# The load of the next tile's fields moves from SyncE's queue to ScalarE's

## What was changed

The issue of the load is taken out of SyncE's loop over chunks. ScalarE issues it on its own queue, behind its copy of flip 6, which belongs to step 5 of the tile. Before that it waits until VectorE has drained all steps of the tile before, which read the buffer that is loaded. Size, source, target and semaphore of the load stay.

```diff
+LOAD_AFTER = 6
...
                     sp.dma_start(out_rows[bass.ds(t * P, P), c * CHUNK * E:(c + 1) * CHUNK * E],
                                  staging[:, r * CHUNK * E:(r + 1) * CHUNK * E]).then_inc(stored[r], 16)
-                    if c == 1 and not last:
-
-                        sp.dma_start(x_sb[1 - buf][:, :],
-                                     x_rows[bass.ds((t + 1) * P, P), :]).then_inc(x_in[1 - buf], 16)
...
                     copy_left(t + following, m)
+                    if m == LOAD_AFTER and not last:
+                        if not first:
+
+                            act.wait_ge(drained, t * NSTEP)
+                        nc.scalar.dma_start(x_sb[1 - buf][:, :],
+                                            x_rows[bass.ds((t + 1) * P, P), :]).then_inc(x_in[1 - buf], 16)
                     if m % 2 == 1:
```

## The computation

```python
xi = x[:, IDX_I]
xj = x[:, IDX_J]
out = jnp.einsum('bpe,pfe->bpf', xi, W) * xj      # x: 2048 x 32 x 64, W: 496 x 64 x 64
```

## Baseline

| | before |
|---|---|
| three runs | 759.97, 760.01, 760.92 us (median 760.01) |
| span of the profiled execution | 760.0 us |
| PE matmul busy | 668.9 us (88%) |
| DVE (VectorE) busy | 645.2 us (85%) |
| ACT (ScalarE) busy | 248.5 us (33%) |
| POOL (GpSimd) busy | 174.1 us (23%) |
| DMA moved | 285.15 MB, mean 375 GB/s |
| chain that ended last | PE 44%, DVE 26%, DMA 19%, issue 9%, ACT 1% |

### Profiler output for the unedited kernel

One profiled execution on the slowest core, in us unless ns is written; L12 is line 12 of the kernel. 1 busy time (PEld: TensorE's weight loads), 2 busy tenths in 40 slices (PEclk: granted clock), 3 DMA queues, 4 the chain that ended last, 5 costly groups with the idle time before them and its releaser, 6 DMA issues.

```text
span 760.0 us, 12323 instructions
## 1 busy us (share of the span) xinstructions
PE 668.9 (88%) x3776; PEld 581.3 (76%) x3776; DVE 645.2 (85%) x815; ACT 248.5 (33%) x416; POOL 174.1 (23%) x147
## 2 busy tenths in 40 slices
PE   5777779979898998989899898989989898998995
PEld 4555668868787887878788787878878787887884
DVE  5999879978798987978899787989879787997996
ACT  7545323313232332323223232323323232332320
POOL 3312122312222231222223122222312222231220
PEclk9767899999999999999999999999999999999998
DMA  5798699999999999999999999999999999999998
GB/s 200 285 367 280 264 337 404 343 418 378 376 419 359 426 338 426 388 383 414 349 426 349 423 387 378 419 356 426 340 422 391 383 420 349 426 347 425 401 416 368
DMA packets 41566, 285.15 MB, mean 375 GB/s; under 512 B 4624, under 2 KB 4752, under 8 KB 39632
## 3 DMA queue, kind: packets, MB, share of 16 engines
q1 hardware_dynamic: 39744, 278.41, 91.3%
q0 software_dynamic: 1808, 6.55, 2.9%
HBM read 24.90 MB, written 260.05 MB: 375 GB/s over the span
## 4 chain that ended last, share of the span: by engine, by line
PE 44%; DVE 26%; DMA 19%; issue 9%; ACT 1%; DVEq 0%; SPq 0%
PE products L349 36%; DVE staging L389 22%; DMA out<-staging 19%; PE flip_bank L326 8%; DVE w_parts L374 4%; ACT w_parts L277 1%; DMA w_raw<-w 0%; DVEq L385 0%; ACT left L268 0%; SPq L213 0%; ACT x_high L263 0%; SPq L202 0%
## 5 line engine op out<-in xcount | busy, mean ns | idle before, releaser
L389 DVE TENSOR_TENSOR staging<-products,x_sb 128x640 f32<-128x640 f32 (+15 forms) x784 | 604.0, 827 | 100.0 <-DMA out<-staging 50.5
L349 PE MATMUL products<-w_parts,left 128*128 128x512 f32 (+7 forms) x2752 | 606.0, 366 | 79.0 <-DVE staging L389 67.6
L349 PEld LDWEIGHTS products<-w_parts,left 128*128 128x128 f32 x2752 | 469.8, 199 | 159.6 <-DVE staging L389 55.3
L268 ACT CAST left<-flip_bank 128x512 fp32r<-128x512 f32 x256 | 150.3, 587 | 490.9 <-PE flip_bank L326 490.8
L235 POOL TENSOR_TENSOR x_low<-x_sb,x_high 128x512 f32<-128x512 f32 x128 | 166.2, 1299 | 513.4 <-ACT x_high L263 513.4
L326 PE MATMUL flip_bank<-ident,x_high 128*128 128x128 f32 x512 | 105.9, 290 | 5.4 <-POOL x_low L235 5.4
L326 PE MATMUL flip_bank<-ident,x_low 128*128 128x128 f32 x512 | 104.0, 287 | 0.0
L263 ACT CAST x_high<-x_sb 128x512 fp32r<-128x512 f32 x128 | 79.7, 623 | 1.3 <-DMA x_sb<-x 1.2
L326 PEld LDWEIGHTS flip_bank<-ident,x_high 128*128 128x128 f32 x512 | 66.6, 147 | 12.3 <-issue 5.4
L326 PEld LDWEIGHTS flip_bank<-ident,x_low 128*128 128x128 f32 x512 | 68.6, 149 | 0.0
L374 DVE TENSOR_TENSOR w_parts<-w_raw,w_parts 64x1024 fp32r<-64x1024 f32 x31 | 41.2, 1328 | 8.3 <-ACT w_parts L277 7.3
## 6 DMA issues: line engine op xcount, KB each, us to landing
out<-staging SPq DMA_DIRECT2D x256, 992.0 KB, 5.2
x_sb<-x SPq DMA_DIRECT2D x15, 1024.0 KB, 8.1
w_raw<-w POOLq DMA_DIRECT2D x12, 512.0 KB, 4.5
w_raw<-w SPq DMA_DIRECT2D x3, 512.0 KB, 6.3
x_sb<-x SPq DMA_DIRECT2D x1, 896.0 KB, 5.5
w_raw<-w POOLq DMA_DIRECT2D x1, 256.0 KB, 4.8
x_sb<-x SPq DMA_DIRECT2D x1, 128.0 KB, 2.4
```

Source lines behind the costliest of these rows:

```text
L268: nc.scalar.copy(left[:, m % LEFTS, :, :], flip_bank[m % 2][:, :, :]).then_inc(left_set, 1)
L349: done = nc.tensor.matmul(products[k % PSLOTS][:, place * E:(place + cut) * E], left[:, i // 2 % LEFTS, 2 * part + i % 2, :], w_parts[:, p ...
L389: done = nc.vector.tensor_tensor(staging[:, at * E:(at + n) * E], products[k % PSLOTS][:, place * E:(place + n) * E], x_sb[buf][:, j * E:( ...
```

## Measured

Change in run time: -3.2%.

The changed kernel takes 736.5 us (735.85 to 736.87) against 760.46 us of before in the same runs: a ratio of 0.9684, 95% interval 0.9664 to 0.9704.

The account below looks back on a forecast made before the run. TensorE and VectorE were taken to bound most of each tile, the DMA engines the stretch around the load. Of 50.5 us of VectorE's waits for stores, about 10 would return: 760 - 10 = 750 us, range 738 to 764.

Parts of the forecast that it names:

- Around the load the DMA engines set the pace, and it takes longer than its bytes need: At the next tile's field load, DMA engines bound the kernel; the load takes some 2.1 us beyond its bytes' 2.5 us.
- A fifth of the 50.5 us back, about 10 us, if reads and writes overlap a little: Of VectorE's 50.5 us of waits for stores over the run, about 10 us are won; the DMA work itself stays.
- On its own queue the load no longer stands whole ahead of the third store: On ScalarE's queue the load no longer precedes the third store whole; both transfers share the 16 engines; no separate size.
- Most of the wait moves to later stores: Since the DMA work stays, most of VectorE's 50.5 us wait for stores to free the staging ring moves to later stores.
- The load starts within a microsecond of its present place: ScalarE reaches the issue after flip 6, near step 5, so the load starts within about a microsecond of its present place.
- The way to the other side, stores delayed by the interleaving, 767 us: Load interleaved with two or three stores delays all; VectorE waits about 0.5 us more in 15 tiles; chance of slower 0.22.

## Afterwards

### Why the prediction was wrong

The kernel took 736.5 us where 750 were predicted, with 738 as the lower bound. The main cause: in the stores' own queue, the load's HBM reads stand eight in a row per DMA engine and take 447 ns each; in a queue of their own they take 316, so the load costs the DMA engines 2.49 us per tile instead of 3.60. With the load left in SyncE's queue, in one piece and in its place, but read from SBUF (which leaves out the fields of all tiles but the first), the kernel took 735.2 us: all of the gain, with only the HBM reads gone. Some 9 to 11 of the 24 us seem to come by way of TensorE's clock, which falls behind the long wait at the dear reads; the point on the clock says how far this is shown.

- **"Around the load the DMA engines set the pace, and it takes longer than its bytes need": right.** The excess was read from the rate as 2.1 us per load. The packets show 1.1 us (8 packets x (447 - 309) ns). The rest of the shortfall was not the load's own cost; stores of 587 and 636 ns, where 300 is usual, stand right ahead of it, and such of 587 still do after the change.
- **"A fifth of the 50.5 us back, about 10 us, if reads and writes overlap a little": this step failed, twice.** The sum left the DMA work of the load nearly as it was. First, that was too dear: the queue of its own took away nearly all of the excess, 15.8 us over 15 loads (53.7 to 37.9 us of the 16 engines' time). Second, VectorE's wait for stores was the wrong ruler. It fell only from 50.5 to 41.0 us, and when TensorE was kept busy through its wait it did not fall at all (51.3 us), yet the kernel became 11 us faster.
- **What the prediction left out: the clock.** The sum had no term for it. During the long wait TensorE was idle for 2.7 to 2.9 us per tile and came back at 1.2 GHz. With the load as before but the wait filled by repeated transposes, the clock stayed at 2.4 GHz from the third tile on and the kernel took 751.2 us against 762.3, 11 us less. A steady tile takes 44.46 us before, 43.70 with the wait filled, 42.58 after the change. The filled wait took 0.67 us of idle time from the DMA engines and left the load at 3.58 us; the change took 0.70 us of idle time and 1.11 us of the load. So over 13 steady tiles some 9 us of the gain are the idle time and some 14 the read packets. That the idle time is all the clock's is argued from the filled wait, not shown apart: with the load in two pieces it fell to 0.67 us although the clock still fell in 12 of 14 tiles.
- **"On its own queue the load no longer stands whole ahead of the third store": true, but not what counts.** With the load in two pieces in the stores' queue no store stood behind more than half of it, and the kernel took 764.3 us against 762.5, with packets at 498 ns. With eight pieces, one packet per engine between two stores, the packets took 310 ns in the same queue, and the kernel 745.1 us against 761.3; it stayed behind the change by 3.3 us in the first tile, where the fields came late, and by 0.40 us in each steady tile, most of it in stretched stores.
- **"Most of the wait moves to later stores": right.** 28 waits became 59, and their sum fell by a fifth, 9.5 us. It did not set the time.
- **"The load starts within a microsecond of its present place": right for the second load**, issued at 98.89 us instead of 99.13; the first, in the tile that prepares the weights, came at 23.62 instead of 26.80. With the load on GpSimd's queue, released with the second store, the kernel took 740.0 us, so the moment is not the cause.
- **The way to the other side, stores delayed by the interleaving, 767 us:** the stores did take longer to land, 6.2 instead of 5.2 us in the median, and VectorE's waits still fell. It did not come.

The Trainium skill, page "DMA: Bandwidth & Descriptors", section "Issuing engines are not separate DMA queues", says that issuing from several engines only saves the sequencer's time for the issue. Here the two differ: moving one issue of 0.35 us per tile won 3.2%, and the packets of the load became 29% shorter. The same page, section "Queues, rings and completion order", says that each DMA engine takes turns between the queues that have work for it, packet by packet. This trace agrees for the first reads: in 218 of 224 cases (14 loads behind the first, 16 engines) the first three alternate with stores, 309 ns and some 300 to 340. The page "TensorE: Matmul & The Clock Gate", section "HAM oscillation — how this bites in real kernels", describes a kernel whose clock drops when TensorE waits for DMA. The trace agrees, with 0.50 behind a wait of 2.7 us; here TensorE waits for VectorE, which waits for a store.

What stays open: why reads that follow each other in the stores' queue are slow, when the last four or five of a load on ScalarE's queue also followed each other and took 309 ns each. No run took the two apart. So it is shown that a row of HBM reads in the stores' queue is the cost, and not shown what makes it dear.

### What to carry to other kernels

Where one queue carries a stream of stores, try the loads in a queue of their own, and read the packets' durations by size and queue: a busy share of nine tenths hid packets here that took 447 ns where 309 would do. Add up load and stores, since what one packet saves another may pay. When a DMA wait stops TensorE, look at the granted clock behind the wait too: the wait can be paid a second time there, and that share does not stand under any wait for DMA. The size of the wait itself is a poor measure of what its removal wins.

### What the runs showed of the hardware

- Eight HBM reads of 8 KB in a row behind stores of the same queue took 447 ns each, rows of four 498, single ones between stores 310; from SBUF, eight in a row took 316. With the single ones the stores' packets took 39.69 us per tile instead of 39.39 to 39.47.
- With the load on GpSimd's queue, the 16 packets that start first in each load took 620 to 870 ns in the mean of a load from the second on, which neither ScalarE's queue nor single pieces showed in the steady tiles. The stores took 38.89 us per tile instead of 39.39, so the sum of both was the same, 41.88 us.
- Behind an idle time of 2.7 us TensorE's clock stood at 0.50 of full in the next 3 us (1.2 instead of 2.4 GHz), and fell so in each of the 14 tiles; with repeated transposes behind the wait and idle times of 2.6 to 2.8 us it fell in 10 of 14, and with idle times of about 0.5 us it stayed at 1.00.
